# The expert stage dissolved into the attention stage: four expert blocks beside each head

## The edit

`stage_experts` is gone. Its work is cut into units, each with a result in one PSUM bank: "x" (the transpose of 128 gathered rows), "h" twice (4 of the 8 column blocks of the first product each), "y" (the second product, 8 chunks). TensorE takes a unit chunk by chunk behind the maximum tiles of a position; VectorE copies each finished unit out, the "y" unit with the gate multiplied in. Seven blocks stand beside the maximum tiles ahead of head 0, four blocks beside each of the 16 heads. ScalarE does the Gelus of the seven blocks ahead of head 0, and those of a head's four blocks together, ahead of the exponentials of quad 18 (quad 5 in the last head); at that place TensorE has the first product of the fourth block and the second of the first. The ring of maximum tiles has 2 banks instead of 4, and units have 2. A position is one of the four score blocks of a quad; the tiles of a quad are now shared 1, 1, 1, 1 over its positions (before 1, 2, 0, 1). Each block's w1 and w2 (1 MB each) are loaded from DRAM for that block into one of two buffers; the loads of all experts' weights in the two first stages are gone. GpSimd adds the scaled rows with an accumulating indirect DMA onto `side_dram`, which the first stage fills with x and the bias; its sums of before are gone. The list of tokens also carries the gates.

```
-MAX_RING = 4
+MAX_RING = 2
+X_RING = 2
+FIRST_START, FIRST_BLOCKS, HEAD_BLOCKS, UNITS, SLOTS = 16, 7, 4, 4, 4
+PART = KF // 2
+def first_units():
+    order = [("x", 0, 0), *hidden_units(0)]
+    for b in range(1, FIRST_BLOCKS):
+        order += [("x", b, 0), *hidden_units(b), ("y", b - 1, 0)]
+    return order + [("y", FIRST_BLOCKS - 1, 0)]
+def head_units():
+    ahead = [unit for b in range(HEAD_BLOCKS - 1) for unit in (("x", b, 0), *hidden_units(b))] + [("x", HEAD_BLOCKS - 1, 0)]
+    together = [*hidden_units(HEAD_BLOCKS - 1), ("y", 0, 0)]
+    return ahead, together, [("y", b, 0) for b in range(1, HEAD_BLOCKS)]
+def spread_head(together_at, end):
+    ahead, together, behind = (chunks_of(units) for units in head_units())
+    at = {(u, n): [] for u in range(NQ) for n in range(4)}
+    for k, chunk in enumerate(ahead):
+        at[divmod(k * (4 * together_at + 2) // len(ahead), 4)].append(chunk)
+    at[together_at, 2] += together
+    for k, chunk in enumerate(behind):
+        at[divmod(4 * together_at + 4 + k * 4 * (end - together_at - 1) // len(behind), 4)].append(chunk)
+    return at
+GELU_AT, GELU_AT_LAST = 18, 5
+HEAD_BESIDE, LAST_BESIDE = spread_head(GELU_AT, NQ), spread_head(GELU_AT_LAST, 13)
...
 stage_tokens, SyncE:
-                    for e in (0, 1):
-                        sp.dma_start(w1_sb[:, :, e, :], w1_dram[e]).then_inc(w1_loaded, 16)
+                    sp.dma_start(side_dram[0:S, :], x_rows).then_inc(side_begun, 16)
 stage_tokens, GpSimd:
+                    for n in range(BIAS_PARTS):
+                        rows = slice(n * (S // BIAS_PARTS), (n + 1) * (S // BIAS_PARTS))
+                        pool.dma_start(side_dram[rows, :], b_proj.to_broadcast([S // BIAS_PARTS, D]),
+                                       accum_op=ALU.add).then_inc(bias_added, 16)
 stage_queries, SyncE:
-                    for e in range(E // 2):
-                        sp.dma_start(w2_sb[:, e], w2_dram[e]).then_inc(w2_loaded, 16)
...
 stage_attend:
-                TILE_SHARE = (0, 1, 3, 3, 4)
+                TILE_SHARE = (0, 1, 2, 3, 4)
+                    def load_w1(h, b, free):
+                        expert = sp.value_load(expert_of[0:1, bass.ds(block_of(h, b), 1)], min_val=0, max_val=E - 1)
+                        if free is not None:
+                            wait_apart(sp, "sp", xu_ready, START + free + 1)
+                        q = buffer_of(h, b)
+                        sp.dma_start(w1_now[q], w1_dram[bass.ds(expert, 1)].rearrange("e p k f -> (e p) k f")).then_inc(w1_here[q], 16)
 VectorE:
+                    def take_unit(h, unit):
+                        kind, b, part = unit
+                        q, at = buffer_of(h, b), psX[:, bank_of(h, unit), :]
+                        dve.wait_ge(xu_ready, START + unit_at(h, unit) + 1)
+                        if kind == "x":
+                            ins = dve.tensor_copy(xgT[q][:], at[:, 0:D].rearrange("p (k t) -> p k t", k=KD))
+                        if kind == "h":
+                            ins = dve.tensor_copy(hidden[:, b % SLOTS, PART * part:PART * part + PART, :], at.rearrange("p (k t) -> p k t", k=PART))
+                        if kind == "y":
...
+                            ins = dve.tensor_scalar(y_now[q][:], at[:, 0:D], gate, None, ALU.mult)
+                        ins.then_inc(xu_done, 1)
-                            for n in range(max(len(tiles), M_LINKS)):
-                                if n < len(tiles):
-                                    t, _ = tiles[n]
+                            for n in range(4):
+                                for t, _ in tiles_at(tiles, n):
                                     unit = t + turns_before(u)
-                                    tile(before_head + unit, max_slot(j, unit), STREAM[t])
+                                    tile(before_head + unit, max_slot(j, unit), STREAM[t], PAD if t == NTL - 1 else 0)
...
+                                for unit in units_over(beside(h)[u, n]):
+                                    take_unit(h, unit)
 ScalarE:
+                    def gelu(h, b):
+                        act.wait_ge(xu_done, START + unit_at(h, ("h", b, KF // PART - 1)) + 1)
+                        act.activation(hidden[:, b % SLOTS, :, :], hidden[:, b % SLOTS, :, :], ACT.Gelu).then_inc(gelu_done, 1)
+                            if u == (GELU_AT_LAST if is_last(h) else GELU_AT):
+                                for b in range(HEAD_BLOCKS):
+                                    gelu(h, b)
 TensorE:
+                    def chunk(h, unit, c):
+                        kind, b, part = unit
...
+                        if c == 0 and not (h is None and n < X_RING):
+                            pe.wait_ge(xu_done, START + n + 1 - X_RING)
...
+                        if kind == "h":
...
+                            for k in range(KD):
+                                ins = pe.matmul(at[:, c * P:(c + 1) * P], w1_now[q][:, k, f * P:(f + 1) * P], xgT[q][:, k, :],
+                                                start=(k == 0), stop=(k == KD - 1))
+                        if kind == "y":
+                            if c == 0:
+                                pe.wait_ge(gelu_done, START + block_of(h, b) + 1)
+                                pe.wait_ge(w2_here[q], START + 16 * twice + 16)
+                            ins = pe.matmul(at[:, 0:D], hidden[:, b % SLOTS, c, :], w2_now[q][:, c, :], start=(c == 0), stop=(c == KF - 1))
+                        if c == unit_chunks(unit) - 1:
+                            ins.then_inc(xu_ready, 1)
                                 if n == PRODUCTS_AT[u] and last:
                                     products(*last)
+                                for unit, c in beside(h)[u, n]:
+                                    chunk(h, unit, c)
```

More of the change, by code:

```diff
@@ L51 @@
 START = 1
+FIRST_START = 16
 CREDIT = 2
 RING = 3
-MAX_RING = 4
+MAX_RING = 2
+X_RING = 2
 def tile_width(tile):
@@ L94, with unit_chunks, hidden_units, chunks_of @@
 FIRST_TILES = TILES_LATE + TILES_EARLY[:AHEAD]
+SLOTS = 4
+FIRST_BLOCKS = 7
+UNITS = 4
+PART = KF // 2
+HEAD_BLOCKS = 4
+assert FIRST_BLOCKS + HEAD_BLOCKS * H == NB
+def unit_chunks(unit):
+    return {"x": 1, "h": PART, "y": KF}[unit[0]]
+def hidden_units(b):
+    return [("h", b, part) for part in range(KF // PART)]
+def first_units():
[7 more added lines that the diff above has]
+    return ahead, together, [("y", b, 0) for b in range(1, HEAD_BLOCKS)]
+def chunks_of(units):
+    return [(unit, c) for unit in units for c in range(unit_chunks(unit))]
+def spread_first(tiles, start):
+    chunks = chunks_of(first_units())
+    at = [[] for _ in range(tiles)]
+    for k, chunk in enumerate(chunks):
+        at[start + k * (tiles - start) // len(chunks)].append(chunk)
+    return at
[7 more added lines that the diff above has]
+        at[divmod(4 * together_at + 4 + k * 4 * (end - together_at - 1) // len(behind), 4)].append(chunk)
+    return at
+FIRST_ORDER = first_units()
+HEAD_ORDER = sum(head_units(), [])
+FIRST_BESIDE = spread_first(len(FIRST_TILES), FIRST_START)
+GELU_AT, GELU_AT_LAST = 18, 5
+HEAD_BESIDE, LAST_BESIDE = spread_head(GELU_AT, NQ), spread_head(GELU_AT_LAST, 13)
+def units_over(chunks):
+    return [unit for unit, c in chunks if c == unit_chunks(unit) - 1]
 def const_layout():
@@ L125, in const_array @@
     put("tok", pos)
+    put("unused", np.stack([S + r, 0 * r], 1).reshape(-1))
     put("scan", (np.arange(TOPK * E * NT) % NT != 0))
@@ L862, in stage_attend @@
-        def stage_attend(num, rden, den_last, side, o_stored, o_summed, raw_loaded):
+        def stage_attend(num, rden, den_last, side_late, weights, hidden, o_stored, o_summed, raw_loaded):
             scope = ExitStack()
@@ L905, in stage_attend, with block_of, buffer_of, used_twice @@
                 assert FIRST_TURN + 2 < len(FIRST_TILES)
-                FIRST_UNITS, HEAD_UNITS = len(FIRST_TILES) + 1, NTL + 2
+                PAD = (NTL + 2) % MAX_RING and MAX_RING - (NTL + 2) % MAX_RING
+                FIRST_UNITS, HEAD_UNITS = len(FIRST_TILES) + 1, NTL + 2 + PAD
                 assert 2 * HEAD_UNITS % MAX_RING == 0
+                def block_of(h, b):
+                    return b if h is None else HEAD_BLOCKS * h + FIRST_BLOCKS + b
+                def buffer_of(h, b):
+                    return b % 2 if h is None else (FIRST_BLOCKS + b) % 2
+                def used_twice(h, b):
+                    return b // 2 if h is None else HEAD_BLOCKS // 2 * h + (FIRST_BLOCKS + b) // 2
+                def unit_at(h, unit):
+                    return FIRST_ORDER.index(unit) if h is None else UNITS * (HEAD_BLOCKS * h + FIRST_BLOCKS) + HEAD_ORDER.index(unit)
+                def bank_of(h, unit):
+                    return (FIRST_ORDER if h is None else HEAD_ORDER).index(unit) % X_RING
+                assert len(FIRST_ORDER) == UNITS * FIRST_BLOCKS and len(HEAD_ORDER) == UNITS * HEAD_BLOCKS
+                def gathers_of(h, b):
```

(95 more changed lines are left out.)

326 lines of the change are left out of this document (105 added, 221 removed).

## What the kernel has to compute

```
def reference(x, c_attn_w, c_attn_b, c_proj_w, c_proj_b, router_w, w1, w2):   # x: (1, 4096, 256)
    xn = layernorm(x)
    # 16 heads of 16; heads 0 to 2 scale one third of the keys by 1.6 and renormalize
    q, k, v = split(xn @ c_attn_w + c_attn_b)
    attn = softmax(causal(q @ k.T / 4))
    a = (attn @ v) @ c_proj_w + c_proj_b
    # router: top 2 of 8 experts per token, weights renormalized, capacity 1280 for each expert and choice
    for k in range(2):
        expert_in = tokens of each expert, in slots
        h = gelu(einsum('ech,ehf->ecf', expert_in, w1))       # w1: (8, 256, 1024), exact gelu
        y = einsum('ecf,efh->ech', h, w2)                     # w2: (8, 1024, 256)
        out += y at each token's slot * gate
    return x + a + out
```

## Where the time went without the edit

| | |
|---|---|
| time, median of 3 runs | 2375.91 us (2373.83 to 2380.59) |
| profiled execution, its own time | 2375.79 us |
| its span | 2374.0 us, 54252 instructions |
| mean granted clock of TensorE | 0.942 |
| busy PE / PEld / DVE / ACT / POOL | 88% / 46% / 66% / 56% / 24% |
| DMA | 156.24 MB, mean 66 GB/s |

### Profiler output for the unedited kernel

The page is one execution under the profiler, slowest core; times in us unless marked ns, Lnnn a source line. Parts: engine busy times, 40 slices in busy tenths (PEclk is TensorE's granted clock), DMA queues, the critical chain, the costliest instruction groups (busy, mean ns, idle before and its releaser), DMA issues. The chain is left out here.

```text
span 2374.0 us, 54252 instructions
## 1 busy us (share of the span) xinstructions
PE 2097.7 (88%) x15763; PEld 1096.1 (46%) x15764; DVE 1557.3 (66%) x2893; ACT 1323.2 (56%) x2547; POOL 571.2 (24%) x746
## 2 busy tenths in 40 slices
PE   6574999999993999989989999889899999999985
PEld 5224999999993233333333333333333333333324
DVE  7521222222220998988988989889889898898703
ACT  1241111111110077877877878778778778787880
POOL 1372222222223001130220321311312213114121
PEclk9787999999996589999999999999999999999998
DMA  9593111111111002222221221222211212212244
GB/s 327 106 134 63 36 35 35 38 38 35 35 35 41 28 17 60 53 64 63 46 71 51 60 69 42 70 59 54 64 63 45 68 58 57 66 44 71 49 161 118
DMA packets 106228, 156.24 MB, mean 66 GB/s; under 512 B 20600, under 2 KB 60086, under 8 KB 105734
## 3 DMA queue, kind: packets, MB, share of 16 engines
q1 hardware_dynamic: 82758, 113.47, 16.4%
q0 software_dynamic: 18656, 35.31, 7.5%
q10 hardware_dynamic: 4576, 4.47, 0.5%
HBM read 92.70 MB, written 73.34 MB: 70 GB/s over the span
## 5 line engine op out<-in xcount | busy, mean ns | idle before, releaser
L1129 DVE TENSOR_REDUCE mxp<-psM 128x1 f32<-128x512 f32 (+2 forms) x2304 | 1311.0, 638 | 187.5 <-PE psM L1242 106.1
L1205 ACT ACTIVATE probs<-psS 128x512 f32<-128x512 f32 (+1 forms) x2192 | 1119.1, 598 | 375.9 <-PE psS L1275 351.1
L1275 PE MATMUL psS<-qa,ka 50*128 50x512 f16 (+3 forms) x2304 | 684.2, 373 | 83.6 <-ACT probs L1205 58.2
L1255 PE MATMUL psM<-ka,qa 48*128 48x512 f16 (+2 forms) x2304 | 681.8, 380 | 72.9 <-DMA ka<-qk_scratch 36.3
L1297 PE MATMUL psO<-probs,vh 128*32 128x512 f32 (+2 forms) x5056 | 594.3, 550 | 0.7 <-ACT probs L1205 0.7
L1275 PEld LDWEIGHTS psS<-qa,ka 50*128 50x128 f16 x2304 | 175.1, 94 | 539.4 <-ACT probs L1205 474.4
L1255 PEld LDWEIGHTS psM<-ka,qa 48*128 48x128 f16 x2304 | 190.5, 94 | 334.8 <-DVE mxp L1129 251.2
L823 PEld LDWEIGHTS psH<-xgT,w_now 128*128 128x128 f32 x2272 | 266.6, 193 | 3.6
L823 PE MATMUL psH<-xgT,w_now 128*128 128x128 f32 x2272 | 266.9, 276 | 0.0
L760 DVE COPY xgT<-psX 128x256 f32<-128x256 f32 x71 | 30.2, 425 | 351.1 <-PE psX L811 351.1
L1108 POOL COPY vh<-v_all 128x544 f32 x14 | 9.4, 669 | 800.5 <-PE psO L1297 800.5
(11 more groups left out here) (142 smaller groups left out, 1194.4 us busy)
## 6 DMA issues: line engine op xcount, KB each, us to landing
o_scratch<-oT SPq DMA_DIRECT2D x128, 256.0 KB, 3.9
w_sb<-w SPq DMA_DIRECT2D x16, 1024.0 KB, 9.7
o_scratch<-o_scratch POOLq DMA_DIRECT2D x45, 256.0 KB, 4.1
y_scratch<-wv SPq DMA_DIRECT2D x71, 128.0 KB, 1.7
qa<-qk_scratch SPq DMA_DIRECT2D x116, 64.0 KB
ka<-qk_scratch SPq DMA_DIRECT2D x116, 64.0 KB
w_sb<-x SPq DMA_DIRECT2D x8, 512.0 KB, 6.1
xn_scratch<-w_sb ACTq DMA_DIRECT2D x8, 512.0 KB, 7.2
```

Source lines behind the costliest of these rows:

```text
L1129: dve.tensor_reduce(mxp[:, i, c:c + 1], psM[:, slot, 0:tile_width(tile)], AX, ALU.max).then_inc(m_done, 1)
L1205: act.activation(probs[u % 2][:, m, 0:w], psS[:, n % RING, 0:w], ACT.Exp).then_inc(exp_done, 1)
L1255: ins = pe.matmul(psM[:, slot, 0:w], qa[jg][rows, i * P:(i + 1) * P], ka[jg][rows, c * CH:c * CH + w], start=True, stop=not diagonal, tile ...
L1275: ins = pe.matmul(out_at[:, col:col + w], ka[j][rows, kb * P:(kb + 1) * P], qa[j][rows, (qt + 1) * CH - w:(qt + 1) * CH], start=True, stop ...
```

## A guess before measuring

The prediction took TensorE alone to bound the expert stage, and TensorE, just ahead of VectorE, the changed heads. 2376 less 534, plus 288 for 16 heads, plus 45 for seven blocks, less 5 gave 2170 us, range 2050 to 2300.

## Measured

New time over old: 1.2026, so slower.

The changed kernel takes 2860.76 us (median of 4 runs, 2849.78 to 2873.52) against 2378.25 us before (median of 4). The ratio is 1.2026 with a 95% interval of 1.1966 to 1.2087: slower by a fifth, where 2170 us were forecast.

The account below looks back on a forecast made before the run.

Parts of the forecast that it names:

- 534 us for the expert stage with its boundary: Expert stage of the kernel before: its 71 blocks, 514 us, and a stage boundary of some 20 us go.
- 5 us for lighter first stages: First stages, ahead of the attention stage: forecast to be 5 us shorter in all.
- TensorE the longest engine in a head: Attention heads: TensorE at 101 us per head, just ahead of VectorE at 89; ScalarE 72 plus about 7.
- 9 us for coupling: Attention heads: two maxima banks leave VectorE one tile ahead during 1.07 us products, plus the quad 18 wait; 101 becomes 110.
- 110 us per head: Length of each of 16 attention heads after the change, 18 us more than before, 288 us in all.
- 29 us of TensorE: Attention heads: four expert blocks beside each head add 29 us to TensorE's estimated 72 us.
- true work: TensorE's own work in an attention head of the kernel before, estimated at 72 of 92 us.
- At quad 18: Within a head: all engines wait for one block's first product and its Gelu, some 5 us.
- Seven blocks beside the first tiles: Ahead of head 0: seven blocks, 50 us of TensorE, add 45 us beside the first maximum tiles.
- The way to slower: Attention heads: two-bank ring and in-order waits make work additive, 126 us per head, 2426 us total; slower given 0.10.
- Weight loads of 8 MB per head: Expert weight loads beside each attention head, against 60 GB/s moved before: should stay hidden.

## Review

### Why the prediction was wrong

The main cause of the slowdown is that the ring of PSUM banks for the maximum tiles went from four to two. That edit alone, made in the kernel before with its expert stage kept, took the time from 2378 to 2823 us (ratio 1.1846), and together with the even shares of tiles, as the change has them, to 2781 us (ratio 1.1604, interval 1.1471 to 1.1736), which is 400 of the change's 483 us. On top of that the move of the experts gained nothing. Against the kernel before with both of those edits, the first maximum tile of the changed kernel starts 453 us earlier (316.1 for 769.3), its heads take 453 us longer (2315.7 for 1862.7), and the rest is a loss of 73 us (64 ahead of head 0, 10 at the end). In the changed kernel the first stage also stands still for the DMAs that add the bias; without them its first maximum tile starts 72.8 us earlier still, so by estimate the move would then come out about even.

The span was forecast to fall by 206 us and rose by 474, a miss of 680. Of these, 547 are the heads, 88 the stages ahead of the first maximum tile, 36 the stretch ahead of head 0 and 10 the end.

Step by step:

- The forecast took off 534 us for the expert stage with its boundary and 5 us for lighter first stages. Up to the first maximum tile the changed kernel is 450.8 us shorter (766.9 to 316.1), not 539. Most of this miss is one thing. The first stage has eight new DMAs that add the bias onto 4 MB of rows in DRAM, and without them the first maximum tile came 72.8 us earlier. The forecast had read the list of what goes (the weight loads) and not what comes. The 15 us left aren't accounted for; with the adds left out, the 534 us taken off for the expert stage come out to within about that.
- The forecast made TensorE the longest engine in a head, at 101 us, added 9 us for coupling, and so took 110 us per head, 18 more than before. This is the step that failed: a head takes 144.7 us, 52.1 more. The forecast named the two banks and the products that hold TensorE for 1 us, and then gave them a few us of a head. In the kernel before, with the expert stage kept, two banks and even shares cost 23.9 us of each head. One quad of that run shows how to price it. From the start of its last maximum tile a score and the products hold TensorE for 1.40 us (1501.43 to 1502.83), and 0.42 us more pass until VectorE can start on the next tile, 1.82 us in all. VectorE has 1.14 us of work in hand at that moment, the rest of one tile and a whole one of 0.62 us. It stood still for 0.68 us. The same idle time in all 36 quads would be 24.5 us; over all heads VectorE's idle time rose by 21.4 us per head. The lengths of products (1.07 us) and of a mean tile (0.638 us) were there to be read in the trace of before. The lower granted clock is the lesser part: with two banks alone a head took 28.8 us more on average, and the three heads that ran at full clock still took some 22 us more than the same heads before.
- Four blocks were to add 29 us of TensorE to a head. Mis-sized the other way: with nearly all their products left out a head fell from 144.7 to 128.5 us, so they cost 16.2 us, or 16.4 to 19.3 in the heads where the clock was about as high. They partly fill the time that TensorE spends waiting for VectorE. What else comes with the blocks is 12.1 us (128.5 less 116.4), which wasn't split further: copies on VectorE (for each block 0.42, twice 0.69 and 0.48 us, 9.1 us a head), four Gelus and two table loads on ScalarE (6.8 us a head), weight loads, waits, and a clock of 0.89 for 0.93. Together 28.3 us: beside a ring of two banks the experts cost a head just what their products cost in a stage of their own, where a block took 7.24 us.
- The room that these 29 us were to use was TensorE's time in a head (92 us) less its "true work" (72 us; the forecast's own terms, twice 1.07 us in each of 36 quads, give 77). It wasn't free. It is time in which TensorE, in program order, waits for another engine. Over the heads before, its weight loads waited 29.6 us per head for ScalarE and 12.8 for VectorE; with two banks alone it was 18.3 and 45.6.
- At quad 18 all engines were to wait for one block's first product and its Gelu, some 5 us. Not so for TensorE: in one head of the kernel after it runs the first product of the fourth block from 1270.89 and the second of the first block from 1274.56 to 1278.18, back to back, and is idle for 0.33 us behind them. VectorE has no maximum tile from 1271.7 to 1279.0, though.
- Seven blocks beside the first tiles were to cost 45 us. They took 80.6, of which 16.9 us are the ring and the shares (84.3 us for 67.4 in the kernel before with these two edits). The blocks had been priced at the pace of the expert stage, where the granted clock was 1.00. In this stretch it was 0.50 before and 0.76 after.
- The way to slower that the forecast gave one chance in ten, the ring of two banks and in-order waits between three engines make the work additive, comes nearest. It was priced at 126 us per head, a total of 2426 us. Its size too was short: it added the experts' work to a head of before and left the ring itself unpriced.
- Weight loads of 8 MB per head were to stay hidden. Nothing speaks against it: TensorE's matmuls waited for them for 4.3 us in the whole run, and the DMA engines were a third busy.

The Trainium skill, in "PSUM — Partial Sum Buffer", section "Engine vs sequencer instructions", says that matmuls start and complete in program order, while a weight load may overlap matmuls in flight. The traces agree: with two banks a maximum tile waited 0.57 us for VectorE, and the score product behind it started 0.08 us after that tile and not earlier. The same page, section "Specifications (TRN2)", counts 8 banks per partition, which the kernel before uses up with 3 for scores, 4 for maxima and 1 for products (no run here tests the count itself). So the experts' units could only have banks that the maxima gave up, or the scores or products; the changed kernel with all four banks for maxima was not run.

### What to carry to other kernels

Before a ring of buffers is shortened, work out how long its producer is away in one stretch and compare that with what the remaining buffers hold of the consumer's work: here 1.82 us from one maximum tile to the next across the products, against at most two tiles of 0.62 us, one of them begun, and VectorE ran dry. Halve the ring alone and time it first; here that one edit showed a loss of 445 us, ahead of any rewrite. And gaps of an engine that runs in program order are no room for other work unless what ends them would come no later: price an inserted stretch by what it delays on each engine that waits for this one.

### What the runs showed of the hardware

- Eight accumulating DMAs from GpSimd, 512 KB each, from a row broadcast in DRAM onto rows in DRAM, landed after a median of 43.4 us each, where plain transfers of 512 KB in the same stage landed in 5.4 us. From 60 to 160 us this software queue kept the 16 DMA engines busy for 43.5% of the time with 4.19 MB:

```profile
q0 software_dynamic: 4224, 4.19, 43.5%
...
side_scratch<-b_proj POOLq DMA_DIRECT2D x8, 512.0 KB, 43.4
```

- The end of the first stage waited for them on every engine, for about 70 us, though the program's own wait for them stands two stages later; without them that pause was gone.
- TensorE's granted clock was mostly lower where it had less to do. From 1200 to 1800 us it was 0.97 before, 0.96 after, 0.94 with the experts' products left out and 0.91 with two banks alone, TensorE being busy for 550, 561, 494 and 497 us; with the chunks of a unit together it was 0.98 at 519 us, so the busy time alone doesn't order them. In the pause of the first stage (70.5 to 143.5 us, TensorE busy for 2.6 us) it was 0.53, near the lower of its two levels, 1.2 of 2.4 GHz.
- The same form of product, f32 with 128 columns, lasted 460 ns on average in the kernel after while the granted clock was 0.50 (316 to 362 us) and 297 ns while it was 1.00 (393 to 464 us).
